# The last group of an attention stage worked in halves of its batches, and one tanh of an LSTM moved by one place

### Which function is being tuned?

```python
def _L0_gnn_ref(x, adj, Wg0, bg0, Wg1, bg1, Wih, Whh, bih, bhh):
    h = relu(einsum('ts,bsh->bth', adj, x @ Wg0 + bg0))
    h = relu(einsum('ts,bsh->bth', adj, h @ Wg1 + bg1))
    for p in range(1, MAX_SKIP + 1):              # MAX_SKIP = 4
        nw = Tv // p
        wins = h[:, :nw * p, :].reshape(Bv * nw, p, Hd)
        last = _lstm_last(Wih[p - 1], Whh[p - 1], bih[p - 1], bhh[p - 1], wins)
        idx = arange(nw) * p + (p - 1)
        h = h.at[:, idx, :].set(last.reshape(Bv, nw, Hd))
    return h

def _L1_gnn_ref(h, W, adj):                       # H = 4 heads of 32
    qkv = (h @ W).reshape(Bn, Nn, 3, H, HEAD_DIM).transpose(2, 0, 3, 1, 4)
    q, k, v = (qkv[0], qkv[1], qkv[2])
    mask = where(adj == 0, -inf, 0.0)
    scores = einsum('bhid,bhjd->bhij', q, k) / sqrt(HEAD_DIM) + mask
    out = einsum('bhij,bhjd->bhid', softmax(scores, axis=-1), v)
    return out.transpose(0, 2, 1, 3).reshape(Bn, Nn, OUT_DIM)

x = _layernorm(x + _L0_gnn_ref(x, adj, ...), axis=-1)
x = _layernorm(x + _L1_gnn_ref(x, W, adj), axis=-1)
```

### What was edited?

In the last attention body the exponentials go by halves: four heads of the first two batches, then four heads of the other two. Two heads of one half share one PSUM bank when they are turned, and one copy of 512 columns brings both to SBUF (VectorE for the first half, ScalarE for the second). Values, output turns, reciprocal, scaling, residual and layer norm of each half follow in new functions, with semaphores of their own for the halves. In VectorE's list the last group's three maxima now stand ahead of the scaling of group 13, and the first half of group 15 stands ahead of the statistics of group 14; the shift of group 14 stands behind both halves. At the LSTM's entry the tanh of group 14's cell moves behind the first gate of the first job.

```diff
+half_z, half_bn, half_mv, half_var, half_rstd = (sem(s) for s in ("half_z", "half_bn", "half_mv", "half_var", "half_rstd"))
 half_made, var1_done, var2_done = sem("half_made"), sem("var1_done"), sem("var2_done")
...
     def rstd_2(g, q):
-        if g == LAST:
-            for i, half in enumerate(HALVES):
-                pool.wait_ge(mv2_done, g + 1 + i)
-                pool.tensor_tensor(var2[q][:, half], mv2[q][:, half, 1], eps[:, half], ALU.add).then_inc(var2_done, 1)
-                pool.wait_ge(var2_done, g + 1 + i)
-                pool.tensor_tensor(rstd_last[:, half], var2[q][:, half], minus_half[:, half], ALU.pow).then_inc(rstd2_done, 1)
-            return
         rstd(g, q, mv2, mv2_done, var2, var2_done, rstd2, rstd2_done)
+    def last_rstd(i, half):
+        q = LAST % 2
+        pool.wait_ge(half_mv, i + 1)
+        pool.tensor_tensor(var2[q][:, half], mv2[q][:, half, 1], eps[:, half], ALU.add).then_inc(half_var, 1)
+        pool.wait_ge(half_var, i + 1)
+        pool.tensor_tensor(rstd_last[:, half], var2[q][:, half], minus_half[:, half], ALU.pow).then_inc(half_rstd, 1)
     def add_x1(g, q):
...
         rstd_1(g + 3, r)
-        rstd_2(g - 2, q)
+        if g == LAST + 1:
+            last_rstd(0, HALVES[0])
+        if g - 2 < LAST:
+            rstd_2(g - 2, q)
+        else:
+            last_rstd(1, HALVES[1])
         gather_state(g + 5, r)
...
         mm.then_inc(pT_mm, 1)
+    def last_turn_probs(i, n):
+        pe.wait_ge(exp_done, LAST * HEADS + i * HEADS + 2 * n + 2)
+        pe.wait_ge(pT_done, LAST * HEADS + 2 * i + n - 1)
+        for h in (2 * n, 2 * n + 1):
+            for b in (2 * i, 2 * i + 1):
+                mm = pe.transpose(bank[:, PT_BANK[n], batch(h % 2 * 2 + b % 2)], probs[h][:, b, :], ident[:])
+        mm.then_inc(pT_mm, 1)
     def values(g, q):
...
             pe.wait_ge(v_done, g + 3)
-        if g == LAST:
-            pe.wait_ge(oT_done, g)
         for b in range(GB):
-            out_bank = VALUE_BANK if g < GROUPS - 2 else TOKEN_BANK if g < LAST else LAST_T_BANK[b // 2]
+            out_bank = VALUE_BANK if g < GROUPS - 2 else TOKEN_BANK
             for h in range(HEADS):
...
                                start=True, stop=True)
-            if b == GB - 1 or (g == LAST and b == GB // 2 - 1):
-                mm.then_inc(pv_mm, 1)
+        mm.then_inc(pv_mm, 1)
+    def last_values(i):
+        pe.wait_ge(pT_done, LAST * HEADS + 2 * i + 2)
+        pe.wait_ge(oT_done, LAST)
+        for b in (2 * i, 2 * i + 1):
+            for h in range(HEADS):
+                mm = pe.matmul(bank[head(h), LAST_T_BANK[i], batch(b)], v[LAST % 3][:, b, head(h)], probsT[:, h, batch(b)],
+                               start=True, stop=True)
+        mm.then_inc(pv_mm, 1)
     def turn_outputs(g, q):
...
             return
+        pe.wait_ge(oT_done, g + 1)
+        if g == LAST - 1:
+            pe.wait_ge(scaled_done, g)
         for b in range(GB):
-            if b == 0 or (g == LAST and b == GB // 2):
-                pe.wait_ge(oT_done, g + 1 + b * 2 // GB)
-            if b == 0 and g >= GROUPS - 2:
-                pe.wait_ge(scaled_done, g)
-            out_bank = VALUE_BANK if g < LAST else LAST_BANK[b // 2]
-            mm = pe.transpose(bank[:, out_bank, batch(b)], oT[q][:, batch(b)], ident[:])
-            if b == GB - 1 or (g == LAST and b == GB // 2 - 1):
-                mm.then_inc(o_mm, 1)
+            mm = pe.transpose(bank[:, VALUE_BANK, batch(b)], oT[q][:, batch(b)], ident[:])
+        mm.then_inc(o_mm, 1)
+    def last_turn_outputs(i):
+        pe.wait_ge(oT_done, LAST + 1 + i)
+        if i == 0:
+            pe.wait_ge(scaled_done, LAST)
+        for b in (2 * i, 2 * i + 1):
+            mm = pe.transpose(bank[:, LAST_BANK[i], batch(b)], oT[LAST % 2][:, batch(b)], ident[:])
+        mm.then_inc(o_mm, 1)
     def middle(n):
...
     def body(g, q):
+        if g > LAST:
+            return
         r = (q + 1) % 2
-        if g != LAST + 1:
-            turn_outputs(g - 2, q)
+        turn_outputs(g - 2, q)
+        if g == LAST:
+            values(g - 1, r)
+            last_turn_probs(0, 0)
+            turn_outputs(g - 1, r)
+            last_turn_probs(0, 1)
+            last_turn_probs(1, 0)
+            last_values(0)
+            last_turn_probs(1, 1)
+            last_turn_outputs(0)
+            last_values(1)
+            last_turn_outputs(1)
+            return
         if g > 0:
...
         turn_states(g + 4, q)
-        if g == LAST:
-            turn_outputs(g - 1, r)
         turn_probs(g, 3)
...
         copy_ax(g, q)
-        if not last_group(g - 4):
+        if not last_group(g - 4) and not last_group(g - 3):
             pass1_tanh(g - 4, q)
...
         for n, k in enumerate(gates_of(j.step)):
+            if j.number == 0 and n == 1:
+                pass1_tanh(GROUPS - 2, GROUPS % 2)
             act.wait_ge(gate_mm, j.gates + (n + 1))
...
         reach(act, o_mm, g - 1)
-        if g == LAST:
-            for i, half in enumerate(HALVES):
-                act.wait_ge(pv_mm, g + 1 + i)
-                act.copy(oT[q][:, columns_of(half)], bank[:, LAST_T_BANK[i], columns_of(half)]).then_inc(oT_done, 1)
-            return
         act.wait_ge(pv_mm, g + 1)
-        out_bank = VALUE_BANK if g < GROUPS - 2 else TOKEN_BANK
-        act.copy(oT[q][:], bank[:, out_bank, :]).then_inc(oT_done, 1)
+        act.copy(oT[q][:], bank[:, VALUE_BANK, :]).then_inc(oT_done, 1)
+    def last_copy_oT(i, half):
+        act.wait_ge(pv_mm, LAST + 1 + i)
+        if i == 0:
+            act.wait_ge(o_mm, LAST - 1)
+        act.copy(oT[LAST % 2][:, columns_of(half)], bank[:, LAST_T_BANK[i], columns_of(half)]).then_inc(oT_done, 1)
+    def last_exponentials(h, half):
+        act.wait_ge(max_done, LAST * HEADS + h + 1)
+        if half is HALVES[0]:
+            act.wait_ge(pT_mm, (LAST - 1) * HEADS + h + 1)
+            if h == 0:
+                act.wait_ge(rden_done, LAST - 1)
+        for b in range(half.start, half.stop):
+            e = act.activation(probs[h][:, b, :], bank[:, S_BANK[h], batch(b)], ACT.Exp,
+                               bias=neg_max[:, h, b:b + 1], accum_out=den[LAST % 2][:, b * HEADS + h:b * HEADS + h + 1])
+        e.then_inc(exp_done, 1)
     def exponentials(g, q, h):
...
     def copy_pT(g, h):
-        if not exists(g) or (g == LAST and h < HEADS - 1):
+        if not exists(g):
             return
...
         act.copy(probsT[:, h, :], bank[:, PT_BANK[h % 2], :]).then_inc(pT_done, 1)
+    def last_copy_pT(i, n):
+        half = HALVES[i]
+        act.wait_ge(pT_mm, LAST * HEADS + 2 * i + n + 1)
+        act.wait_ge(pT_done, LAST * HEADS + 2)
+        act.copy(probsT[:, 2 * n:2 * n + 2, columns_of(half)],
+                 bank[:, PT_BANK[n], :].rearrange("j (h c) -> j h c", h=2)).then_inc(pT_done, 1)
     def first_k():
...
         r = (q + 1) % 2
+        if g == LAST:
+            last_exponentials(0, HALVES[0])
+            copy_pT(g - 1, 3)
+            for h in range(1, HEADS):
+                last_exponentials(h, HALVES[0])
+            for h in range(HEADS):
+                last_exponentials(h, HALVES[1])
+            last_copy_pT(1, 0)
+            last_copy_oT(0, HALVES[0])
+            last_copy_pT(1, 1)
+            last_copy_oT(1, HALVES[1])
+            scalar_norm2(g - 2, q)
+            scalar_norm2(g - 1, r)
+        if g >= LAST:
+            return
         exponentials(g, q, 0)
-        if g <= LAST:
-            copy_pT(g - 1, 3)
+        copy_pT(g - 1, 3)
         exponentials(g, q, 1)
...
         copy_pT(g, 1)
-        if g == LAST:
-            copy_pT(g, 3)
-        else:
-            copy_oT(g - 1, r)
+        copy_oT(g - 1, r)
         copy_pT(g, 2)
-        if g == LAST + 1:
-            scalar_norm2(g - 3, r)
-            scalar_norm2(g - 2, q)
     attention_schedule(body)
...
     maximum(0, 0)
-    def last_copy_pT(g, h):
-        dve.wait_ge(pT_done, g * HEADS + h)
-        dve.wait_ge(pT_mm, g * HEADS + h + 1)
-        dve.wait_ge(pv_mm, g)
-        dve.tensor_copy(probsT[:, h, :], bank[:, PT_BANK[h % 2], :]).then_inc(pT_done, 1)
+    def last_copy_pT(n):
+        dve.wait_ge(pT_mm, LAST * HEADS + n + 1)
+        dve.wait_ge(pT_done, LAST * HEADS)
+        dve.wait_ge(pv_mm, LAST)
+        dve.tensor_copy(probsT[:, 2 * n:2 * n + 2, columns_of(HALVES[0])],
+                        bank[:, PT_BANK[n], :].rearrange("j (h c) -> j h c", h=2)).then_inc(pT_done, 1)
     def last_copy_oT(g, q):
...
         dve.tensor_copy(oT[q][:], bank[:, TOKEN_BANK, :]).then_inc(oT_done, 1)
+    def last_reciprocal(i, half):
+        heads = slice(half.start * HEADS, half.stop * HEADS)
+        dve.wait_ge(exp_done, (LAST + 1 + i) * HEADS)
+        dve.reciprocal(rden[LAST % 2][:, heads, 0], den[LAST % 2][:, heads]).then_inc(rden_done, 1)
     def last_half(g, q, i, half):
         dve.wait_ge(o_mm, g + 1 + i)
-        if i == 0:
-            dve.wait_ge(rden_done, g + 1)
```

(27 more changed lines are left out.)

### What did one profiled run look like?

One profiled execution on the slowest core, in us unless ns is written; L12 is line 12 of the kernel. 1 busy time (PEld: TensorE's weight loads), 2 busy tenths in 40 slices (PEclk: granted clock), 3 DMA queues, 4 the chain that ended last, 5 costly groups with the idle time before them and its releaser, 6 DMA issues.

```text
span 482.3 us, 9922 instructions
## 1 busy us (share of the span) xinstructions
PE 453.5 (94%) x3477; PEld 367.8 (76%) x3477; DVE 365.2 (76%) x780; ACT 371.2 (77%) x1005; POOL 220.6 (46%) x245
## 2 busy tenths in 40 slices
PE   8999999999999999999999999979999899989972
PEld 7889988867777899999888787846766676667651
DVE  2777888878686777877665578566999989998766
ACT  3788888886767666676756745688999999999994
POOL 1033334455445343443422132321478877886664
PEclk9999999999999999999999999998999999999997
DMA  6331210100000000000000001000011221120003
GB/s 187 99 89 60 65 45 22 43 1 0 1 2 0 1 1 1 0 1 1 0 1 0 0 24 43 1 22 23 25 46 46 64 71 46 46 65 27 24 23 88
DMA packets 30509, 15.74 MB, mean 33 GB/s; under 512 B 1120, under 2 KB 30464, under 8 KB 30464
## 3 DMA queue, kind: packets, MB, share of 16 engines
q1 hardware_dynamic: 30112, 15.01, 10.9%
q10 hardware_dynamic: 352, 0.15, 0.1%
HBM read 10.96 MB, written 4.19 MB: 31 GB/s over the span
## 4 chain that ended last, share of the span: by engine, by line
PE 70%; ACT 19%; issue 4%; DVE 4%; POOL 1%; POOLq 0%; ACTq 0%; DVEq 0%
PE bank L588 17%; PE bank L589 16%; PE bank L590 16%; ACT probs L1034 14%; PE bank L804 4%; PE bank L818 3%; PE bank L622 3%; PE bank L599 3%; PE bank L609 3%; PE bank L734 1%; DVE neg_max L1228 1%; ACT v L1011 1%; PE bank L793 1%; ACT gate L989 1%; ACT gate L944 1%
## 5 line engine op out<-in xcount | busy, mean ns | idle before, releaser
L989 ACT ACTIVATE gate<-bank,gate_bias 128x512 f32<-128x512 f32 (+1 forms) x182 | 112.8, 666 | 22.2 <-PE bank L590 21.2
L1034 ACT ACTIVATE probs<-bank,neg_max 128x128 f32<-128x128 f32 x256 | 91.3, 403 | 1.9 <-DVE neg_max L1228 1.6
L495 POOL TENSOR_TENSOR cell<-gate,cell 128x512 f32<-128x512 f32 (+1 forms) x32 | 43.1, 1347 | 80.3 <-ACT gate L989 80.1
L588 PE MATMUL bank<-state_hi,wih_lo 128*128 128x512 f32 (+1 forms) x182 | 71.6, 393 | 1.5 <-ACT gate L944 0.9
L590 PE MATMUL bank<-state_hi,wih_hi 128*128 128x512 f32 (+1 forms) x182 | 70.9, 390 | 0.0
L589 PE MATMUL bank<-state_lo,wih_hi 128*128 128x512 f32 (+1 forms) x182 | 70.9, 389 | 0.0
L995 ACT ACTIVATE cell_tanh<-cell 128x512 f32<-128x512 f32 (+1 forms) x50 | 30.7, 613 | 50.3 <-DVE cell L1209 45.6
L1034 ACT ACTIVATION_READ_ACCUMULATOR probs<-bank,neg_max 128x1 f32 x256 | 61.9, 242 | 0.0
L588 PE MATMUL bank<-hid_hi,whh_lo 128*128 128x512 f32 (+1 forms) x128 | 49.8, 389 | 0.0
L589 PE MATMUL bank<-hid_lo,whh_hi 128*128 128x512 f32 (+1 forms) x128 | 49.0, 383 | 0.0
L590 PE MATMUL bank<-hid_hi,whh_hi 128*128 128x512 f32 (+1 forms) x128 | 48.9, 382 | 0.0
(11 more groups left out here) (132 smaller groups left out, 1041.9 us busy)
## 6 DMA issues: line engine op xcount, KB each, us to landing
xr<-in_x SPq DMA_DIRECT2D x32, 256.0 KB, 2.9
out_dram<-res SPq DMA_DIRECT2D x15, 256.0 KB, 2.4
w_raw<-in_L_gnn_Wih SPq DMA_DIRECT2D x4, 256.0 KB, 4.2
w_raw<-in_L_gnn_Whh SPq DMA_DIRECT2D x3, 256.0 KB, 3.4
out_dram<-res_last SPq DMA_DIRECT2D x2, 128.0 KB, 2.1
wqkv<-in_L_gnn_W SPq DMA_DIRECT2D x1, 192.0 KB, 2.8
wg<-in_L_gnn_Wg ACTq DMA_DIRECT2D x2, 64.0 KB, 2.4
bg_rows<-in_L_gnn_bg SPq DMA_DIRECT2D x2, 64.0 KB, 4.4
```

The source lines that it names most:

```text
L495: pool.tensor_tensor(c, columns(gate[j.turn][GATE_F], j.p), c, ALU.mult).then_inc(kept_done, 1)
L588: pe.matmul(out_bank, lo, x_hi, start=first, stop=False)
L989: act.activation(columns(gate[j.turn][k], p), columns(bank[:, j.banks + k, :], p), GATE_FUNCTION[k], bias=gate_bias[:, 4 * (p - 1) + k:4 * ...
L1034: e = act.activation(probs[h][:, b, :], bank[:, S_BANK[h], batch(b)], ACT.Exp, bias=neg_max[:, h, b:b + 1], accum_out=den[q][:, b * HEADS ...
```

### How long did it take before?

| | us |
|---|---|
| time before, median of 3 runs (lowest to highest) | 484.29 (484.13 to 484.38) |
| the profiled execution's own time | 484.13 |
| span of the profiled execution | 482.3 |
| TensorE busy | 453.5 (94%) |
| ScalarE busy | 371.2 (77%) |
| VectorE busy | 365.2 (76%) |
| GpSimd busy | 220.6 (46%) |

### Did it help?

The edit hardly moved the run time (+0.20%).

The changed kernel took 485.0 us (median of 20 runs, 483.94 to 485.23) against 484.03 us for the kernel before beside it (483.05 to 484.88). The ratio is 1.0020, 95% interval 1.0014 to 1.0026: slower by about 0.97 us, or 0.2%, where no change was forecast, and above the forecast range, which ended at 484.8 us. The profiled execution spans 483.26 us (its own time 485.11 us), 0.97 us more than the 482.29 us before; the views print spans to a tenth, the hundredths are the trace's.

A forecast was written before the change was run, and what follows sets the result against it. ScalarE was taken to set the pace at the LSTM entry, the chain over VectorE and GpSimd at the end. Terms: -0.25 us, with +0.2 us at the end, read as no change: 484.2 us, range 483.5 to 484.8.

The forecast's parts named there:

- the late shift of group 14: Attention's end: group 14's shift near 477.5 us instead of 476.65 us, ScalarE's normalisation ending near 479.2 us instead of 478.34 us.
- the in-order stores: SyncE's store queue at the end: group 14 issued at 479.2 us, the last half near 480.0 us, as before.
- their bunching: End of the kernel: the last half's 512 KB at near 300 GB/s come bunched, costing up to 0.4 us.
- VectorE's gain: Attention's end: VectorE's last normalisation ends near 479.1 us instead of 479.94 us, a gain of 0.85 us.
- VectorE's start on the last group: Attention's end: VectorE starts the last group's first half after the 13th shift, near 472.5 us, about 2.1 us earlier.
- the issues: SyncE's store queue: about 0.4 us an issue, from group 14's at 479.2 us to the last half's near 480.0 us.
- The entry: LSTM entry: one gate ahead fills ScalarE's 0.34 us idle before group 14's tanh; TensorE moves up about 0.25 us.
- the earlier softmax: Attention's end: softmax by halves gives outputs about 1.7 us earlier for the first half, 0.6 us for the second.
- this delay: scale(13) behind three maxima of 0.63 us each: GpSimd's add and group 12's normalisation end about 1.2 us later.

### Why was the prediction wrong?

**The main cause of the loss.** The change put VectorE's and GpSimd's work for the second layer norm of group 14 behind the last group's first half, and group 14's shift behind both halves. Group 14 is still normalised by ScalarE and still stored ahead of the last group on an in-order queue. So its normalisation ended 1.41 us later (18.06 against 16.65 us after the mark, which the table explains), and both halves of the last group waited for its store. With group 14's old order put back and the rest of the change kept, the kernel took 483.91 us, ratio 0.9996 (0.9987 to 1.0004) to the kernel before, where the changed kernel had 1.0020 (1.0014 to 1.0026).

The table shows the end, in us from one mark: the start of TensorE's mask matmuls for group 15, which all versions reach by the same code. The last three columns are the changed kernel with one edit each: the last group's first half stored ahead of group 14; group 14's old order on VectorE and GpSimd put back; GpSimd's add of group 14 held until VectorE's shift of group 13 is done.

| | before | changed | first half's store first | group 14 first | add after shift |
|---|---|---|---|---|---|
| ScalarE starts to normalise group 14 | 15.00 | 16.41 | 16.42 | 14.88 | 16.28 |
| VectorE starts its last normalisation | 17.65 | 17.49 | 17.50 | 17.84 | 17.37 |
| the second half's store is issued | 18.28 | 19.05 | 18.51 | 18.47 | 18.93 |
| end of the span | 20.60 | 21.76 | 21.31 | 20.76 | 21.64 |

**The path was right, its sizes were not.** The prediction named the late shift of group 14, the in-order stores and their bunching, and then let them cancel VectorE's gain: the last store as late as before, plus 0.2 us (of up to 0.4 us) for the bunching. The last store was issued 0.77 us later (19.05 against 18.28 us), and from its issue to the end it took 2.71 us instead of 2.32 us, 0.39 us more. That is 1.16 us at the end where 0.2 us was put.

**The step that failed: VectorE's start on the last group.** The prediction let the first half start as soon as the shift of group 13 was due (four elements a partition, which ScalarE's normalisation of that group needs), near 472.5 us, 10.8 us after the mark, and put the shift itself at next to nothing; the half started 11.61 us after the mark. The shift took 1.23 us, against 0.10 us before, because GpSimd's add of group 14 had started 0.06 us ahead of it. VectorE's last normalisation was to come 0.85 us earlier; it came 0.16 us earlier (17.49 against 17.65 us). Group 14's normalisation ended 18.06 us after the mark where 17.5 us was forecast, and the last store was issued at 19.05 us where 18.3 us was forecast.

**Why the shift stood still.** Before, the add waited 0.58 us for VectorE's scaling of group 14, and the shift, whose inputs were ready 0.58 us earlier, started 0.004 us ahead of it. After, the add follows GpSimd's root of group 13 (the reciprocal root of the variance) at once, and the shift needs that root: it starts 0.06 us behind the add, in all three changed kernels in which nothing holds the add. With the add held until the shift was done, the shift took 0.16 us, and the next VectorE instruction with two SBUF inputs, which started 0.23 us behind the add, 1.32 us instead of 0.43 us. The Trainium skill (SBUF — State Buffer, section "Who interferes with whom") says that a VectorE instruction with two SBUF inputs contends with a GpSimd instruction that reads SBUF, through a read interface that they share, and that the order of issue decides which of them blocks. The trace agrees for this add: 1.23 us beside its 1.27 us where the shift came second, 0.10 us where it came first. It doesn't show it for every pair: with the change, VectorE's add of x1 for the second half, with two SBUF inputs, started 0.29 us into GpSimd's 1.01 us root of group 14 (four elements a partition) and took 0.42 us as usual. Why that root doesn't hold it is not shown.

**The stall isn't what separates the kernels.** Holding the add left the time at 485.04 us (ratio 1.0019), and with group 14's old order the stall was still there (1.23 us) without a loss. In that order the wait for GpSimd's add is due in any case, since group 14's statistics read what it writes. That the stall made the loss larger than was forecast follows from the late start above, but no run shows it: holding the add only passed the stall on.

**The second step: the issues.** The prediction took 0.4 us for each store's issue, so 0.8 us from group 14's to the second half's. It was 0.96 us (479.59 to 480.55 us). Sending the first half's store ahead of group 14's, with nothing else moved, brought the second half's issue from 19.05 to 18.51 us after the mark and the end from 21.76 to 21.31 us (time 484.74 us, ratio 1.0008, 0.9999 to 1.0017). So the place of that one store carried about 0.45 us of the 1.16 us.

**The entry was under-sized.** The moved tanh was put at 0.25 us; TensorE's second job started 0.45 us earlier after group 14's gates (4.71 against 5.16 us), and within 0.01 us of that in all five traces that have it. It was worked out from ScalarE's 0.34 us of idle time ahead of the tanh, which is counted from the end of the gate's record; but neighbouring ScalarE records overlap by about 0.1 us (before, the tanh's ends at 99.89 us and the next begins at 99.80 us), so the room was larger than that. Alone the moved tanh measured 0.9997 (0.9988 to 1.0006), which doesn't settle whether the whole kernel keeps its gain: the stretch behind it varied by 0.6 us between executions.

**The sum.** -0.45 us at the entry and +1.16 us at the end make +0.71 us; measured was +0.97 us, and +0.71 us lies within the interval (1.0014 to 1.0026 of 484.03 us is 0.68 to 1.26 us). The two traces fill the gap with 0.25 us on the way to the entry, ahead of all that the change touches. But the same sum falls short by about 0.3 us with the moved tanh alone, with the first half's store first and with the add held (by 0.33, 0.32 and 0.29 us), and by 0.04 us with group 14's old order, each with an interval of about 0.4 us to either side, so part of the entry's gain may be lost on the way. That stays open.

**Why the earlier softmax won nothing.** The outputs of the first half were turned about 2.0 us earlier counted from the mark (10.53 against 12.56 us for the whole group before; 1.7 us was forecast). But VectorE's layer-norm work didn't wait for them. It hung on GpSimd's add of group 14, which started 10.50 us after the mark before and 10.39 us after. Before, that add waited for VectorE's scaling of group 14. After, the scaling itself waited 0.38 us for GpSimd's normalisation of group 12, which ended 9.14 us after the mark instead of 8.20 us: the scaling of group 13, on which GpSimd's work hangs, now stands behind three maxima. The prediction had this delay, at 1.2 us. That it took up what the softmax had won is read from these waits; no run put the maxima back. Even with group 14's old order the last normalisation starts 0.19 us later than in the kernel before (17.84 against 17.65 us).

### What carries over to other kernels?

Work that is moved ahead in one engine's list delays what stood there: follow that work to its last consumer, here another engine and an in-order store queue, before the gain is booked. At a kernel's end, ask for each store when its data are ready and which issues stand ahead of it. When two engines that were taking turns begin to overlap, look for a VectorE instruction with two SBUF inputs that starts just behind a GpSimd instruction that reads SBUF.

### What did the runs show of the hardware?

A VectorE instruction of four elements a partition with two SBUF inputs took 1.23 us where it started 0.06 us behind GpSimd's add, 0.10 us where it started 0.004 us ahead of it, and 0.10 to 0.18 us elsewhere in these traces. A store's issue on SyncE's queue took 0.37 us where the queue had been idle before it and 0.49 to 0.51 us right behind another: the same first-half store took 0.51 us behind group 14's and 0.37 us by itself. From the issue of the last 128 KB store to the end of the span it took 2.29 to 2.32 us where the store ahead of it had been issued 1.2 us earlier, and 2.71 to 2.80 us with 256 KB or more issued up to 0.96 us ahead of it.
